# Weighted attention with its exponentials kept by query and turned on TensorE, and a new order of loads

**Profile.** The page is one execution under the profiler, slowest core; times in us unless marked ns, Lnnn a source line. Parts: engine busy times, 40 slices in busy tenths (PEclk is TensorE's granted clock), DMA queues, the critical chain, the costliest instruction groups (busy, mean ns, idle before and its releaser), DMA issues.

```text
span 376.9 us, 7216 instructions; the slowest of 8 cores (371.2 to 376.9 us)
## 1 busy us (share of the span) xinstructions
PE 332.6 (88%) x2618; PEld 196.6 (52%) x2618; DVE 282.0 (75%) x638; ACT 227.5 (60%) x494; POOL 97.3 (26%) x94
## 2 busy tenths in 40 slices
PE   1975879999999999998999899999899999996474
PEld 0863545654553554687886456645543344442233
DVE  4567756857997976144349889999899999976675
ACT  1233355586578769605614645778899799971452
POOL 1564312300020000005331201101636466581000
PEclk9988998999999999999999989999999999996859
DMA  6879693460053040024668500110030000000001
GB/s 173 172 189 210 125 213 87 61 120 20 6 143 85 4 114 1 3 69 100 171 148 247 138 2 3 45 43 3 2 84 3 1 3 2 1 2 0 0 0 57
DMA packets 33382, 26.88 MB, mean 71 GB/s; under 512 B 3882, under 2 KB 31786, under 8 KB 33322
## 3 DMA queue, kind: packets, MB, share of 16 engines
q1 hardware_dynamic: 30964, 23.81, 25.5%
q0 software_dynamic: 2384, 2.62, 4.4%
HBM read 14.95 MB, written 0.52 MB: 41 GB/s over the span
## 4 chain that ended last, share of the span: by engine, by line
PE 55%; DVE 19%; DMA 6%; issue 6%; ACT 5%; SPq 4%; POOL 3%; DVEq 0%; ACTq 0%; POOLq 0%
PE e L1267 9%; PE acc L1306 9%; PE bank L1239 8%; PE bank L1207 5%; SPq L631 4%; PE bank L1337 4%; DVE bank L1010 4%; PE bank L1324 3%; DVE wprobs L784 3%; DMA qs<-mrows 2%; PE bank L1223 2%; ACT bank L861 2%; PE bank L1312 2%; PE acc L1304 2%; DMA weights<-in_w_attn 2%
## 5 line engine op out<-in xcount | busy, mean ns | idle before, releaser
L851 ACT ACTIVATE probs<-e 128x512 f32<-128x512 f32 x224 | 118.8, 569 | 44.5 <-PE e L1270 19.9
L1013 DVE TENSOR_REDUCE top<-bank 128x1 f32<-128x512 f32 (+3 forms) x152 | 91.0, 653 | 15.5 <-PE bank L1243 10.1
L1267 PE MATMUL e<-qs,ks 101*128 101x256 bf16 x448 | 80.2, 268 | 2.7 <-DMA qs<-mrows 2.4
L1239 PE MATMUL bank<-ks,qs 98*128 98x512 bf16 (+3 forms) x256 | 71.0, 346 | 4.5 <-DMA ks<-parts_k 2.6
L784 POOL TENSOR_TENSOR wprobs<-probs,gT 128x512 f32<-128x512 f32 x32 | 43.9, 1377 | 55.4 <-ACT probs L851 34.4
L1267 PEld LDWEIGHTS e<-qs,ks 101*128 101x128 bf16 x448 | 35.9, 98 | 42.1 <-ACT probs L851 15.0
L1306 PE MATMUL acc<-probs,v 128*32 128x256 f32 (+1 forms) x640 | 48.2, 373 | 0.0
L1010 DVE CUSTOM_DVE_ANT_0 bank<-bank,mneg 128x512 f32<-128x512 f32 x64 | 42.7, 713 | 1.3 <-PE bank L1239 0.9
L1239 PEld LDWEIGHTS bank<-ks,qs 98*128 98x128 bf16 x256 | 23.5, 98 | 30.4 <-issue 12.4
L734 POOL TENSOR_SCALAR veps<-mv 128x2 f32<-128x2 f32 x12 | 3.8, 319 | 117.7 <-DVE mv L944 117.7
L861 ACT ACTIVATE bank<-bank,top 128x512 f32<-128x512 f32 x48 | 32.2, 678 | 1.8 <-DVE top L1010 1.8
(11 more groups left out here) (122 smaller groups left out, 500.2 us busy)
## 6 DMA issues: line engine op xcount, KB each, us to landing
qs<-parts_q SPq DMA_DIRECT2D x48, 128.0 KB, 2.4
ks<-parts_k SPq DMA_DIRECT2D x48, 128.0 KB, 2.7
weights<-in_w_attn SPq DMA_DIRECT2D x8, 512.0 KB, 5.7
ffn_area<-in_w SPq DMA_DIRECT2D x2, 1024.0 KB, 8.9
bias_row<-in_b_attn SPq DMA_DIRECT2D x4, 256.0 KB, 7.4
gT<-in_gT SPq DMA_DIRECT2D x1, 1024.0 KB, 6.7
ffn_area<-in_w_down POOLq DMA_DIRECT2D x1, 768.0 KB, 11.3
x<-in_x SPq DMA_DIRECT2D x2, 256.0 KB, 5.2
```

What stands on the lines that cost most here:

```text
L851: nc.scalar.activation(self.probs[:, u % PROBS, 2 * i:2 * i + 2, q0:], self.e[(2 * u + i) % E_BANKS][:, :, q0:], ACT.Exp, scale=ISCALE).th ...
L1013: ins = nc.vector.tensor_reduce(out, bank[:, 0:keys * len(heads)].rearrange("p (h c) -> p h c", c=keys), AX.X, ALU.max)
L1239: ins = mm(bank[:, k * keys:(k + 1) * keys], self.qs[0:K_SEARCH, half_of(n), h, qt * P:(qt + 1) * P], self.ks[0:K_SEARCH, attention_of(n) ...
L1267: ins = mm(e[:, hh, q0:], self.ks[0:K_ALL, attention_of(n) % 2, h, kt * P:(kt + 1) * P], self.qs[0:K_ALL, half_of(n), h, q0:], start=hh == ...
```

**Old kernel.**

| what | value |
| --- | --- |
| time, median of 3 | 380.08 us (378.7 to 381.82) |
| profiled execution, its own time | 378.74 us |
| its span on the slowest core | 376.9 us (cores 371.2 to 376.9) |
| busy: PE, DVE, ACT, POOL | 332.6, 282.0, 227.5, 97.3 us |
| HBM read | 14.95 MB |
| the transfer of the first group's maxima, on the chain of waits | 9.04 us, from 45.44 us on |
| queue q0, between 25 and 60 us | 1.57 MB of 6.02 MB |

**Task.**

```python
def _L1_xattn_ref(query, key_in, value, group_prob, mask, ...):
    q = _split_heads(query @ wq_k + wq_b, H)
    k = _split_heads(key_in @ wk_k + wk_b, H)
    v = _split_heads(value @ wv_k + wv_b, H)
    logits = jnp.einsum('bhqd,bhkd->bhqk', q, k) / jnp.sqrt(dh)
    logits = logits + ((1.0 - mask) * -1000000000.0)[:, None, :, :]
    attn = jax.nn.softmax(logits, axis=-1)
    attn = attn * group_prob[:, None, :, :]
    out = jnp.einsum('bhqk,bhkd->bhqd', attn, v)
    return out.transpose(0, 2, 1, 3).reshape(B, -1, H * dh) @ wo_k + wo_b
```

**Change tried.** In the weighted layer the search's scores are the only ones. After the masked maximum ScalarE writes the exponentials, with their sums, into one of 6 buffers `kept` (queries on partitions). TensorE turns each 128 x 512 tile by four transposes into a bank `e`. Heads 0 and 2 are taken and weighted by DVE straight from PSUM, heads 1 and 3 are copied by ScalarE and weighted by GpSimd in place; the value products then run for 128 queries at a time. The second scores, their mask product, the turned maxima, the sums by product, `maskT` and its load go in this layer. `kept` shares its memory with the gated weights, `wT` with `probs`. The three loads of gated weights, issued together after unit 1's keys, each wait for a named group of their own (`QUIET`). The planner's durations for loads and the first projections, and all of its `HURRY` weights, are new, so the order of operations changes on every engine.

```diff
-SUMMED_BY_PRODUCT = (0,)
 PROBS = 3
+KEPT, TURNED = 6, 3
+BY_DVE = (0, 2)
...
-CELLS = [(n, g, kt) for n in ATT_UNITS for g in range(G) for kt in key_tiles(n)]
+CELLS = [(n, g, kt) for n in ATT_UNITS if not is_weighted(n) for g in range(G) for kt in key_tiles(n)]
+TURNS = [(n, g, i) for n in ATT_UNITS if is_weighted(n) for g in range(G) for i in range(TH * HG)]
...
+QUIET = [(1, 1), (1, 3), (2, 1)]
...
+    return ("weigh_v" if weighted_by_dve(i) else "take_w", n, g, i)
+
+
+E_TAKERS = [("exp", *x, i) for x in CELLS for i in range(2)] + [take_w(*x) for x in TURNS]
...
-        op(("load_x", 0), "sp", 500, work=1200)
-        op(("load_qk", 0), "sp", 500, after=[("load_x", 0)], work=2500)
+        op(("load_x", 0), "sp", 1200, work=2500)
+        op(("load_qk", 0), "sp", 500, after=[("load_x", 0)], work=1450)
...
-        op(("load_vo", 0), "sp", 1050, after=[("load_rope", 0)], work=2800)
+        op(("load_vo", 0), "sp", 1050, after=[("load_rope", 0)], work=4800)
...
-        op(("vinit",), "pool", 1000, [("values", *last_cell(second_half(CROSS)))])
-        op(("mask",), "dve", 700, [("load_mask",), ("norm", 3)])
         op(("mask_neg",), "dve", 700, [("load_mask",), ("norm", 3)])
-        op(("load_gated",), "pool", 4000, [("stack", 1, "k", 2)], late=12000)
-        op(("load_mask",), "pool", 3000, [("out", 0)], late=12000)
+        for i, quiet in enumerate(QUIET):
+            op(("load_gated", i), "pool", 1300, [("max_rows", *quiet)] + ([("load_gated", i - 1)] if i else []), late=7000)
...
-        self.probs = sb("probs", [P, PROBS, HG, HALF], F32)
-        self.wprobs = sb("wprobs", [P, 2, HG, HALF], F32)
+        area = sb("probs_area", [P, TURNED * HG * S], F32)
+        self.probs = area[:, 0:PROBS * HG * HALF].rearrange("p (a h c) -> p a h c", a=PROBS, h=HG)
+        self.wT = area[:].rearrange("p (b h c) -> p b h c", b=TURNED, h=HG)
...
+        area = sb("gated_area", [P, KEPT * S], F32)
+        self.kept = area[:].rearrange("p (k c) -> p k c", k=KEPT)
+        area = area[:].bitcast(BF16)
+        self.wg, self.wu = (area[:, i * F * HID0:(i + 1) * F * HID0].rearrange("p (f h) -> p f h", f=F) for i in range(2))
+        self.xparts = area[:, 2 * F * HID0:].rearrange("p (a b f c) -> p a b f c", a=2, b=3, f=F)
...
-                pool.dma_start(self.wg[:], d["w_gate"].rearrange("(f p) h -> p f h", p=P)).then_inc(done, 16)
-                pool.dma_start(self.wu[:], d["w_up"].rearrange("(f p) h -> p f h", p=P)).then_inc(done, 16)
-                pool.dma_start(self.wd, d["w_down"].rearrange("(h p) o -> p h o", p=P)).then_inc(done, 16)
+                if self.unmet(pool, "max_rows", *QUIET[n]):
+                    pool.wait_ge(*self.ended("max_rows", *QUIET[n]))
+                dst = (self.wg, self.wu, self.wd)[n]
+                src = d[("w_gate", "w_up", "w_down")[n]].rearrange("(h p) o -> p h o", p=P)
+                pool.dma_start(dst, src).then_inc(done, 16)
             elif kind == "load_mask":
 
                 if self.unmet(pool, "out", 0):
                     pool.wait_ge(*self.ended("out", 0))
-                pool.dma_start(self.maskT[:], d["maskT"].rearrange("(t p) c -> p t c", p=P)).then_inc(done, 16)
...
             elif kind == "weigh_p":
-                self.weigh(pool, nc.gpsimd, slice(0, 2), op, done)
-
-    def weigh(self, eng, ops, heads, op, done):
-
...
-        k = heads.stop - heads.start
-        ops.tensor_tensor(self.wprobs[:, u % 2, heads, :], self.probs[:, u % PROBS, heads, :],
-                                      self.gT[:, kt:kt + 1, self.columns(n)].broadcast_to([P, k, HALF]), ALU.mult).then_inc(done, 1)
+                g, i = op[2:]
+                w = TURN_NO[n, g, i] // HG
+                if self.unmet(pool, "take_w", n, g, i):
+                    pool.wait_ge(*self.ended("take_w", n, g, i))
+                if self.unmet(pool, "load_g"):
+                    pool.wait_ge(*self.ended("load_g"))
+                heads = self.turned_of(w, i % HG).rearrange("p (t c) -> p t c", t=T)
+                nc.gpsimd.tensor_tensor(heads, heads, self.gT[:, :, self.query_tile(n, i)], ALU.mult).then_inc(done, 1)
...
+    def turned_free(self, eng, w):
+
+        if w >= TURNED:
+            n, g, i = TURNS[(w - TURNED) * HG]
+            if self.unmet(eng, "values", n, g, i // HG):
+                eng.wait_ge(*self.ended("values", n, g, i // HG))
+        elif w:
+            if self.unmet(eng, "values", *CELLS[-1]):
+                eng.wait_ge(*self.ended("values", *CELLS[-1]))
...
-            elif kind == "total":
+            elif kind == "keep":
                 g, i = op[2:]
-                no = GROUP_NO[n, g]
+                no, t = GROUP_NO[n, g], TURN_NO[n, g, i]
                 qt, keys, (h,) = search_chunks(n)[i]
-                bank = self.bank_of(*op)
                 least = self.top[:, no % 4, qt, 0, h:h + 1]
                 if self.unmet(act, "max", n, g, i):
                     act.wait_ge(*self.ended("max", n, g, i))
-                nc.scalar.activation(bank[:], bank[:], ACT.Exp, bias=least, scale=-1.0,
+                if t >= KEPT:
+                    if self.unmet(act, "turn_w", *TURNS[t - KEPT]):
+                        act.wait_ge(*self.ended("turn_w", *TURNS[t - KEPT]))
+                else:
+                    if self.unmet(act, "down", 2 * GATED + 1):
+                        act.wait_ge(*self.ended("down", 2 * GATED + 1))
+                nc.scalar.activation(self.kept[:, t % KEPT, :], self.bank_of(*op)[:], ACT.Exp, bias=least, scale=-1.0,
                                      accum_out=self.total[:, half_of(n), g, qt, h:h + 1]).then_inc(done, 1)
+            elif kind == "take_w":
+                g, i = op[2:]
+                if self.unmet(act, "turn_w", n, g, i):
+                    act.wait_ge(*self.ended("turn_w", n, g, i))
+                self.turned_free(act, TURN_NO[n, g, i] // HG)
+                nc.scalar.activation(self.turned_of(TURN_NO[n, g, i] // HG, i % HG), self.e[E_NO[op] % E_BANKS][:].rearrange("p a c -> p (a c)"), ACT.Copy).then_inc(done, 1)
...
-                self.weigh(dve, nc.vector, slice(2, 4), op, done)
+                g, i = op[2:]
+                w = TURN_NO[n, g, i] // HG
+                if self.unmet(dve, "turn_w", n, g, i):
+                    dve.wait_ge(*self.ended("turn_w", n, g, i))
+                if self.unmet(dve, "load_g"):
+                    dve.wait_ge(*self.ended("load_g"))
+                self.turned_free(dve, w)
+                nc.vector.tensor_tensor(self.turned_of(w, i % HG).rearrange("p (t c) -> p t c", t=T), self.e[E_NO[op] % E_BANKS][:].rearrange("p a (b c) -> p (a b) c", c=P),
+                                        self.gT[:, :, self.query_tile(n, i)], ALU.mult).then_inc(done, 1)
...
-                if is_weighted(n):
-                    ins = mm(e[:], self.diag_mask, self.maskT[:, kt:kt + 1, self.columns(n)].broadcast_to([P, 2, HALF]), start=False, stop=True,
-                             skip_group_check=True)
+            elif kind == "turn_w":
+                g, i = op[2:]
+                t = TURN_NO[n, g, i]
+                taker = take_w(n, g, i)
+                e = self.e[E_NO[taker] % E_BANKS][:].rearrange("p a c -> p (a c)")
+                if self.unmet(pe, "keep", n, g, i):
+                    pe.wait_ge(*self.ended("keep", n, g, i))
+                if self.unmet(pe, *e_before(taker)):
+                    pe.wait_ge(*self.ended(*e_before(taker)))
+                for kt in range(T):
+                    ins = nc.tensor.transpose(e[:, kt * P:(kt + 1) * P], self.kept[:, t % KEPT, kt * P:(kt + 1) * P], self.ident[:])
             elif kind == "values":
...
+                    qt = op[3]
+                    w = TURN_NO[n, g, HG * qt] // HG
+                    for by_dve, weigh in ((True, "weigh_v"), (False, "weigh_p")):
+                        last = self.last([(weigh, n, g, HG * qt + h) for h in range(HG) if weighted_by_dve(h) == by_dve])
+                        if self.unmet(pe, *last):
+                            pe.wait_ge(*self.ended(*last))
+                    for kt in range(T):
+                        for hh in range(HG):
+                            ins = mm(self.acc[32 * hh:32 * hh + 32, qt * P:(qt + 1) * P], self.v[:, attention_of(n) % 2, kt, HG * g + hh, :],
+                                     self.turned_of(w, hh)[:, kt * P:(kt + 1) * P], start=kt == 0, stop=kt == T - 1, tile_position=(0, 32 * hh))
...
-                    if is_weighted(n):
-                        summed = not totals_by_act(n, g)
-                        if summed:
-                            mm(out, self.ones_right[:], self.probs[:, u % PROBS, hh, :], start=first, stop=False, tile_position=at)
-                        ins = mm(out, vh, self.wprobs[:, u % 2, hh, :], start=first and not summed, stop=last, tile_position=at)
```

(53 more changed lines are left out.)

195 lines of the change are left out of this document (86 added, 109 removed).

**Predicted.** The prediction took PE and DVE as binding the weighted layer together, the smaller saving being 10 us. Sum: 380 - 8 (weighted layer) - 3 (split loads) = 369 us, range 361 to 378.

**After the run.** Change in run time: -4.4%.

The changed kernel takes 362.93 us (median of 4, 361.91 to 363.44) against 379.39 us of the kernel before in the same session: ratio 0.9556, 95% interval 0.9528 to 0.9584, so 4.4% or 16.5 us faster. The profiled execution took 361.91 us, its span is 360.1 us on the slowest core, core 3 (cores 355.0 to 360.1). The page of it: PE 320.5 us busy (332.6 before), DVE 268.9 (282.0), ACT 217.8 (227.5), POOL 92.1 (97.3), HBM read 13.87 MB (14.95). Executions in which the cores of a die ran at a lower granted clock and took some per cent longer are left out of every time and ratio in this text.

A forecast was written before the change was run, and what follows sets the result against it.

The forecast's parts named there:

- The stretch can only shrink if PE and DVE both lose work: Weighted layer, 280 to 300 us: two engines bind at once, DVE busy 19.83 and PE 18.45 of 20 us.
- TensorE loses about 10 us: Weighted layer: second scoring (34 us), sums by product (4) and turned maxima (1 to 2) go; 64 turnings (29 us) come.
- a pair of old scores with its mask product: Weighted layer, TensorE: each takes 0.53 us from start to start, 64 times, 34 us that go.
- The value products, said to be unchanged: Weighted layer, TensorE: the value products keep their columns, so no saving was counted for them.
- DVE loses about 12 us: Weighted layer: weighting from PSUM saves 5 us, the dropped splitting of the maxima for 8 groups about 7 us.
- the faster weighting: Weighted layer, DVE: weighting that reads PSUM takes 0.69 us against 0.86 us, 32 times, 5 us less.
- ScalarE loses about 20 us: Weighted layer: ACT trades 64 exponentials for 32 copies and loses about 20 us.
- 8 us out of the weighted layer: Of the smaller binding saving, 10 us, 8 is taken: six kept buffers allow less search ahead, two banks alternate strictly.
- 3 us from the loads: Split loads move 1.5 MB out of a busy DMA stretch; of PE's 7 us idle, 30 to 60 us, 3 return.
- The other side, 384 us: Weighted layer: DVE waits in the finer chain about 15% of 80 us, costing 12 us; slower had chance 0.08.
- DVE waited almost nowhere before: Weighted layer of the kernel before: in the 80 us there DVE waits almost nowhere.

**Why the prediction was right, and where its reasons were not.**

Forecast were 369 us (361 to 378) and a 78% chance of faster by over 1%; measured were 362.93 us, ratio 0.9556. The direction and range held, the size was two thirds of what came: 11 us forecast, 16.5 measured.

**The main cause.** The gain is a new structure of the weighted layer together with an order of work fitted to it. The new structure, its new loads included, with the planner's old weights took 376.5 to 377.2 us (0.9% faster than before); the old structure with the new weights took 399.1 us (5.0% slower); both together are 4.4% faster. The weighted layer, from the residual add before it to its own last one, took 86.4 us before, 74.8 with the new structure under the old weights and 70.1 in the changed kernel (mean of eight cores). So the structure alone gives 11.6 of the 16.3 us there, and the old weights lose 6.9 us between the first layer's end and the gated layer's end and 4.1 us in the layer ahead of the weighted one. What the new weights add is 4.7 us more in the weighted layer, and that most of the losses ahead of it go away. In the changed kernel three kinds of work on TensorE hold 66% of the chain of waits through the weighted layer. With 48 of its search products issued twice, 9.4 us more of TensorE's busy time, the kernel took 371.27 us, 8 us more.

**"The stretch can only shrink if PE and DVE both lose work."** In the old kernel, order unchanged, this was not so. With half of the mask products left out (about 8 us of TensorE's work) the ratio was 1.003; with less weighting on DVE alone (7.1 us of its busy time) 0.9885; with both 0.998; with 16 us taken from ScalarE on top 0.994; and 0.993 when the second scores did not wait for the turned maxima either. DVE's saving alone arrived in part, and both together gave almost nothing. This is the step of the reasoning that was wrong: it read a nearly full engine as a limit on its work. TensorE's idle time in the two layers grew from 12.3 us to 15 to 18 us in the four kernels with fewer mask products. There the chain of waits changes between DVE, ScalarE and TensorE, with 13.2% of it in gaps without a visible wait. That the lists were waiting for one another is argued from this, and no run gave the old structure an order fitted to the lighter work. A part has another reason: with fewer mask products the granted TensorE clock stood at 0.50 for 8 to 9 us of the weighted layer, where it was 5.5 us before, which by estimate costs less than 2 us more.

**TensorE loses about 10 us.** Right in size, and partly by luck: its busy time from the gated layer's end to the weighted layer's end fell from 143.95 to 132.61 us. Four transposes took 0.465 us where 0.46 was read. But a pair of old scores with its mask product, priced at 0.53 us, took 0.47 us on average from start to start, so that 64 of them were 30 us and not 34. The value products, said to be unchanged, lost some 2 us: 16 times 1.01 us now, 32 times 0.56 before. The rest of the fall fits the clock, which the sum did not have: between the same two points it stood at 0.50 for 8.1 us before and 1.3 us now (mean of the cores), where sixteen value products took 1.86 us, against twice 0.56 us at 1.00.

**DVE loses about 12 us.** Right in size: 139.52 to 125.90 us in the same interval. But the faster weighting is not a cheaper operation. Reading SBUF it took 0.69 us in the median and 1.757 at worst; reading PSUM it takes 0.684 and 0.692 at worst. What went is interference with GpSimd: all 11 old weightings of over 0.80 us overlapped its work, and the 10 that did not overlap took 0.69 us at most. The Trainium skill, page "SBUF — State Buffer", section "SBUF: two separate sides", says that a DVE operation with two SBUF inputs and a GpSimd operation that reads SBUF lock each other out of a shared port pair for a whole instruction. These durations agree with it; no run varied GpSimd alone.

**ScalarE loses about 20 us.** Wrong: 9.7 us (227.5 to 217.8 on the page), 8.1 us in the interval above (113.44 to 105.31). The count left out that the first group of heads of each half, whose sums came from TensorE before, now needs 16 further exponentials with their sums, at 0.71 and 0.23 us, 15 us. It also left out that 8 copies of turned maxima go, 3 us. As ScalarE did not set the pace afterwards this cost nothing that a run shows.

**8 us out of the weighted layer.** Mis-sized: the weighted layer and the one ahead of it took 138.3 us instead of 156.2, 17.9 us less on the core compared (16.5 on the mean), nearly all of it in the weighted layer. PE's busy time gives 11.3. The other 6.6 us is idle time of PE that ended, a term the sum did not have, though 335 to 345 us showed PE busy 5.74 of 10 us. About 2.6 us of it are waits at the layer's end, 2.62 and 1.39 us then and 1.38 now, where DVE's list served the next layer's norm first. There the clock mattered too: after PE's idle time the granted clock fell to 0.50 (1.2 GHz), and the way from the last value products to the residual add took 8.9 us; with the clock at 1.00 (2.4 GHz) it takes 7.1, though the products at its start are not the same. The Trainium skill, page "TensorE: Matmul & The Clock Gate", section "What's actually happening", says that the clock is throttled by default and activity releases it; the trace agrees.

**3 us from the loads.** Right where it was read, and mostly lost again. PE's idle time between 30 and 60 us fell from 6.8 to 3.2 us while the share of DMA fell from 0.82 to 0.48. On the core compared the end of the first layer comes 2.2 us earlier (103.3 to 101.1), the end of the gated layer only 0.9 us (196.0 to 195.1). The loads were not run apart from the rest.

**The other side, 384 us**, needed DVE to wait in the finer chain. It did not: DVE waited 0.7 us in all for the turned tiles, and its idle time in the weighted layer fell from 11.4 us (86.8 less 75.44) to 5.3 us (69.8 less 64.46). So it was not true either that DVE waited almost nowhere before.

Open is which hand-over of the old lists holds its pace, and whether some other order would have made the old structure faster; of other orders only the one by the new weights was run, and it was slower. Nor was work added to the old kernel, which would be the like test to the added search products. The less-work kernels show only that their own order wastes most of the savings.

**What to carry to other kernels.**

A nearly full engine in a kernel of fixed instruction lists is not yet a limit. Before pricing a saving, see over the whole layer whether the chain of waits stays on that engine or changes between engines with gaps: here 66% on three lines of TensorE after, no line above 13.0% before. A window of a few us misleads: from 300 to 312 us the old chain lay on ScalarE for 62% of the time, and 16 us less work there, on top of the rest, still bought little. If the chain changes, less work may pay only together with a new order. The order has to be fitted to the structure of the whole kernel, for it can lose in unchanged layers what a changed one gains: here the other structure's weights cost 3.7% one way (0.991 against 0.9556) and 5% the other. Once the chain lay on one engine, 9.4 us of added work there cost about 8 us, in the one run that tried it.

**What the runs showed of the hardware.**

In the kernel before, DVE's norm of 128x256 from SBUF to SBUF took 0.403 us at best and 1.361 us at worst, and the three long durations all lie where GpSimd was weighting (two of them, 1.35 and 1.36 us, from 335.73 us on, with GpSimd busy throughout). In the changed kernel the weighting by DVE, which reads one operand from PSUM, stayed within 0.657 to 0.692 us beside the same GpSimd work. Placing an operand in PSUM steadied it more than it sped it up. And beside 64 sets of four fp32 transposes, mixed with other matmuls, the granted TensorE clock stood at 1.00 on core 7 from the first of them at 255.6 us to the residual add at 333.4 us.
